# A six-layer local-attention kernel: steps as functions in a written-out order, and another use of two PSUM banks

## The edit

Each step becomes a function of an iteration and a group, and each engine's body is a list of calls. Queries and keys of a group are turned one after the other in bank 3. Bank 4 (`FA`) takes the output product, now in two halves, and the layer norm; bank 7 (`FB`) keeps gates, hidden and contraction. The layer norm and gates still serve sequence i-2, the contraction and new state now i-3.

```diff
+VLAG = 3
+AHEAD = 1
+FA, FB = 4, 7
-            for i in range(4):
+            for i in range(-2, 4):
                 body(i, i % 2)
-            with eng.Fori(4, ITERS, 2) as i:
+            with eng.Fori(4, ITERS - 2 * AHEAD, 2) as i:
 # TensorE
+            def turn(i, g, q):
+                pe.wait_ge(S["qn_set"], 2 * done(i, g) - 1 + q)
+                if q == 0:
+                    wait(pe, "kz_set", done(i, g, 1))
+                else:
+                    pe.wait_ge(S["qT_set"], done(i, g))
+                for a in range(PR):
+                    for t in range(TT):
+                        c = (t * 2 + q) * GC + a * P
+                        last = pe.transpose(PS[:, 3, a * N + t * P:a * N + (t + 1) * P], qn[:, g % 2, c:c + P], ident[:, :])
+                last.then_inc(S[("tq_mm", "tk_mm")[q]], 1)
+            def project_out(f, p, half):
+                if half == 0:
+                    pe.wait_ge(S["o_set"], NG * f + 2)
+                    wait(pe, "f_xm", f)
+                else:
+                    pe.wait_ge(S["o_set"], NG * f + 4)
+                for c in range(NG * half, NG * half + NG):
+                    last = pe.matmul(PS[:, FA, 0:N], wo[:, c, :], oT[:, p, c, :], start=(c == 0), stop=(c == 2 * NG - 1))
+            def body(i, p):
+                variance(i - 2)
+                turn(i - 1, 3, 1)
+                values(i, 0, p)
+                turn_probs(i - 1, 2)
+                scores(i - 1, 3)
+                project(i, 1, p)
+                weigh(i - 1, 1, 1 - p)
+                contract(i - 3)
+                turn(i, 0, 0)
+                values(i, 1, p)
+                turn(i, 0, 1)
+                project(i, 2, p)
+                scores(i, 0)
+                weigh(i - 1, 2, 1 - p)
+                project_out(i - 1, 1 - p, 0)
+                turn(i, 1, 0)
+                turn_probs(i - 1, 3)
+                turn(i, 1, 1)
+                gates(i - 2)
+                values(i, 2, p)
+                project(i, 3, p)
+                last_gate(i - 2)
+                scores(i, 1)
+                linear(i - 2)
+                turn_probs(i, 0)
+                weigh(i - 1, 3, 1 - p)
+                turn(i, 2, 0)
+                last_linear(i - 2)
+                values(i, 3, p)
+                turn(i, 2, 1)
+                project_out(i - 1, 1 - p, 1)
+                scores(i, 2)
+                turn_probs(i, 1)
+                project(i + 1, 0, 1 - p)
+                centre(i - 1, 1 - p)
+                turn(i, 3, 0)
+                weigh(i, 0, p)
 # ScalarE
+            def body(i, p):
+                squares(i, 0)
+                centred_squares(i - 2)
+                take_queries(i - 1, 3)
+                take_outputs(i - 1, 0, 1 - p)
+                take_keys_T(i - 1, 3)
+                take_probs(i - 1, 2)
+                take_values(i, 0, p)
+                guess_norms(i, 0)
+                squares(i, 1)
+                guess_deviation(i - 2)
+                take_outputs(i - 1, 1, 1 - p)
+                take_queries(i, 0)
+                exponentials(i - 1, 3)
+                take_keys_T(i, 0)
+                take_values(i, 1, p)
+                guess_norms(i, 1)
+                squares(i, 2)
+                finish_norm(i - 2)
+                take_outputs(i - 1, 2, 1 - p)
+                exponentials(i, 0)
+                take_queries(i, 1)
+                take_probs(i - 1, 3)
+                take_keys_T(i, 1)
+                guess_norms(i, 2)
+                take_values(i, 2, p)
+                squares(i, 3)
+                gelu(i - 2)
+                take_outputs(i - 1, 3, 1 - p)
+                take_queries(i, 2)
+                take_probs(i, 0)
+                exponentials(i, 1)
+                take_keys_T(i, 2)
+                take_values(i, 3, p)
+                guess_norms(i, 3)
+                lead_weight(i + 1, 1 - p)
+                take_probs(i, 1)
+                lead_state(i + 2, p)
+                exponentials(i, 2)
 # VectorE
+            def body(i, p):
+                rotate_sin(i, 0)
+                gated(i - 3, 1)
+                sum_squares(i, 0)
+                row_max(i - 1, 3)
+                rotate_cos(i, 1)
+                rotate_sin(i, 1)
+                sum_squares(i, 1)
+                row_sum(i - 1, 3)
+                scale_centred(i - 2)
+                row_max(i, 0)
+                rotate_cos(i, 2)
+                new_state(i - 3, 1 - p)
+                rotate_sin(i, 2)
+                sum_squares(i, 2)
+                row_sum(i, 0)
+                take_gates(i - 2)
+                take_last_gate(i - 2)
+                rotate_cos(i, 3)
+                rotate_sin(i, 3)
+                gated(i - 2, 0)
+                row_max(i, 1)
+                sum_squares(i, 3)
+                row_sum(i, 1)
+                residual(i - 1, 1 - p)
+                row_max(i, 2)
+                row_sum(i, 2)
+                rotate_cos(i + 1, 0)
 # GpSimd
+            def body(i, p):
+                rotate(i, 0)
+                inverse_norms(i, 0)
+                apply_norms(i, 0, 0)
+                apply_norms(i, 0, 1)
+                rotate(i, 1)
+                normalise_probs(i - 1, 3)
+                inverse_norms(i, 1)
+                apply_norms(i, 1, 0)
+                apply_norms(i, 1, 1)
+                split_weight(i, p)
+                rotate(i, 2)
+                normalise_probs(i, 0)
+                inverse_norms(i, 2)
+                apply_norms(i, 2, 0)
+                apply_norms(i, 2, 1)
+                rotate(i, 3)
+                normalise_probs(i, 1)
+                inverse_norms(i, 3)
+                apply_norms(i, 3, 0)
+                apply_norms(i, 3, 1)
+                split_state(i + 2, p)
+                normalise_probs(i, 2)
```

More of the change, by code:

```diff
@@ L220, in sweep @@
         def sweep(eng, body):
-            for i in range(4):
+            for i in range(-2, 4):
                 body(i, i % 2)
-            with eng.Fori(4, ITERS, 2) as i:
+            with eng.Fori(4, ITERS - 2 * AHEAD, 2) as i:
                 body(i, 0)
                 body(i + 1, 1)
-            for i in range(ITERS, ITERS + 2):
+            for i in range(ITERS - 2 * AHEAD, ITERS + 3):
                 body(i, i % 2)
@@ L335, in place @@
                     sp.dma_start(pT[d0:d0 + n, k, slab, :], pc[r:r + n, k, w, :]).then_inc(S[f"moved{k}"], 16)
-            def iteration(i, l, slot):
+            for i in range(ITERS):
+                l, b = i // B, i % B
                 for g in range(NG):
-                    if live(unit(i, g, 2)[0]):
-                        place(i, g)
-                if l is not None:
-                    sp.wait_ge(S["split_lo"], B + i + 1)
[L343 to L357, removed]
+                    place(i, g)
+                    if l and (b, g) == (0, 0):
+                        sp.wait_ge(S["f_y"], B * l)
+                        load_wo(l)
+                    if l and (b, g) == (1, 2):
+                        sp.wait_ge(S["f_am"], 2 * B * l)
+                        load_w1(l)
+                        sp.wait_ge(S["f_y2"], B * l)
+                        load_w2(l)
+                if i + B + 2 < (DEPTH + 1) * B:
+                    sp.wait_ge(S["split_lo"], B + i + 1)
+                    load_piece((i + B + 2) // B % DEPTH, b + 2 & (B - 1), i % 2)
             o_t = out.rearrange("b (t p) d -> p (b t) d", p=P)
@@ L445, in trail_state @@
                                    ALU.subtract).then_inc(S["xl_set"], 1)
[L447 to L496, removed]
@@ new lines, in rotate @@
+            def rotate(i, g):
+                if not live(i):
+                    return
+                hd = DH // 2
+                s4 = t1[:, g % 2].rearrange("p (u d) -> p u d", d=DH)
+                r4 = t2.rearrange("p (u d) -> p u d", d=DH)
+                pool.wait_ge(S["t2_set"], done(i, g))
+                pool.tensor_tensor(s4[:, :, 0:hd], s4[:, :, 0:hd], r4[:, :, hd:DH], ALU.add)
+                pool.tensor_tensor(s4[:, :, hd:DH], s4[:, :, hd:DH], r4[:, :, 0:hd], ALU.add).then_inc(S["add_set"], 1)
@@ new lines, in inverse_norms @@
+            def inverse_norms(i, g):
+                if not live(i):
+                    return
+                k, n = g % 2, done(i, g)
+                pool.wait_ge(S["over_set"], n)
+                pool.tensor_tensor(ssm[:, k, :], over[:, k, :], tiny[:, :], ALU.add).then_inc(S["ssm_set"], 1)
+                pool.wait_ge(S["ssm_set"], n)
+                pool.wait_ge(S["guess_set"], n)
+                pool.tensor_tensor(newton[:, 0, :], guess[:, k, :], guess[:, k, :], ALU.mult).then_inc(S["nw1_set"], 1)
+                pool.wait_ge(S["nw1_set"], n)
+                pool.tensor_tensor(newton[:, 1, :], newton[:, 0, :], ssm[:, k, :], ALU.mult).then_inc(S["nw2_set"], 1)
+                pool.wait_ge(S["nw2_set"], n)
```

(217 more changed lines are left out.)

352 lines of the change are left out of this document (102 added, 250 removed).

## What the kernel has to compute

```python
def attn_layer(x, Wqkv, qs, ksc, Wo):            # 16 heads of 64
    q, k, v = split(x @ Wqkv)
    q, k = l2norm(q) * qs, l2norm(k) * ksc
    q, k = rotary(q, scale), rotary(k, 1 / scale)
    out = local_attention(q, k, v)               # windows of 32, each with the one before, softmax
    return out @ Wo

def ffn_layer(x, g, bln, W1, b1, W2, b2):
    xn = (x - mu) / jnp.sqrt(var + 1e-05) * g + bln
    a, gate = jnp.split(xn @ W1 + b1, 2, -1)     # 341 each
    return a * gelu(gate) @ W2 + b2

for i in range(6):
    x = attn_layer(shift_tokens(x), ...) + x
    x = ffn_layer(shift_tokens(x), ...) + x
return x0 + attention(layernorm(x0)) + x         # x starts as layernorm(x0)
```

## Baseline

| what | value |
|---|---|
| time, median of 3 runs | 2322.07 us (2321.7 to 2324.05) |
| profiled execution: its time, its span | 2318.85 us, 2317.0 us |
| granted TensorE clock, mean | 0.989 |
| TensorE busy | 1963.2 us (85%) |
| VectorE busy | 1580.4 us (68%) |
| ScalarE busy | 1577.6 us (68%) |
| GpSimd busy | 1457.7 us (63%) |

### Profiler output for the unedited kernel

The page is one execution under the profiler, slowest core; times in us unless marked ns, Lnnn a source line. Parts: engine busy times, 40 slices in busy tenths (PEclk is TensorE's granted clock), DMA queues, the critical chain, the costliest instruction groups (busy, mean ns, idle before and its releaser), DMA issues. The chain is left out here.

```text
span 2317.0 us, 54663 instructions
## 1 busy us (share of the span) xinstructions
PE 1963.2 (85%) x18114; PEld 1514.6 (65%) x18114; DVE 1580.4 (68%) x2298; ACT 1577.6 (68%) x3136; POOL 1457.7 (63%) x2211
## 2 busy tenths in 40 slices
PE   3999987888888888888888888888888888888885
PEld 2777765666666666666666666666666666666663
DVE  4777756677767767676767767676767767676762
ACT  3666656776767777676767777676767777676762
POOL 3232328776767767676767767676767767676760
PEclk9999999999999999999999999999999999999997
DMA  3000000111111111111111111111111111111111
GB/s 86 8 4 7 4 8 23 34 31 31 29 35 44 28 30 29 31 38 38 29 32 28 28 48 29 31 29 29 38 41 28 28 30 29 49 29 30 29 26 27
DMA packets 153855, 69.87 MB, mean 30 GB/s; under 512 B 39605, under 2 KB 152771, under 8 KB 153795
## 3 DMA queue, kind: packets, MB, share of 16 engines
q1 hardware_dynamic: 153794, 69.17, 11.9%
HBM read 19.77 MB, written 1.05 MB: 9 GB/s over the span
## 5 line engine op out<-in xcount | busy, mean ns | idle before, releaser
L488 POOL TENSOR_TENSOR arena<-arena,rn 128x512 f32<-128x512 f32 x384 | 393.0, 1045 | 25.5
L466 POOL TENSOR_TENSOR arena<-arena 128x512 f32<-128x512 f32 x192 | 245.2, 1277 | 244.7 <-DVE arena L859 244.6
L614 ACT ACTIVATE arena<-PS 128x512 f32<-128x512 f32 x384 | 217.9, 594 | 199.4 <-PE PS L1021 191.2
L457 POOL TENSOR_TENSOR arena<-arena,rinv 128x512 f32<-128x512 f32 x192 | 200.5, 1044 | 241.3 <-DVE rinv L847 241.3
L857 DVE TENSOR_TENSOR arena<-PS,rot 128x1024 f32<-128x1024 f32 x192 | 235.2, 1225 | 107.5 <-ACT arena L614 68.8
L467 POOL TENSOR_TENSOR arena<-arena 128x512 f32<-128x512 f32 x192 | 243.8, 1270 | 0.0
L1055 PE MATMUL PS<-ident,arena 128*128 128x128 f32 x1536 | 213.8, 277 | 28.3 <-POOL arena L488 24.7
L1110 PE MATMUL PS<-pT,arena 128*64 128x160 f32 (+1 forms) x3072 | 231.6, 293 | 4.0 <-DMA pT<-pc 4.0
L859 DVE TENSOR_TENSOR arena<-PS,rot 128x1024 f32<-128x1024 f32 x192 | 233.2, 1215 | 0.0
L861 DVE TENSOR_REDUCE ss<-arena 128x16 f32<-128x1024 f32 x192 | 232.2, 1209 | 0.0
L1110 PEld LDWEIGHTS PS<-pT,arena 128*64 128x64 f32 x3072 | 184.9, 137 | 48.7 <-issue 44.2
(11 more groups left out here) (147 smaller groups left out, 4725.3 us busy)
## 6 DMA issues: line engine op xcount, KB each, us to landing
pT<-pc SPq DMA_DIRECT2D x1152, 32.0 KB, 1.9
w_raw<-in_L_ffn_Wqkv SPq DMA_DIRECT2D x56, 192.0 KB, 2.6
pT<-pc SPq DMA_DIRECT2D x576, 16.0 KB, 1.8
wo<-in_L_ffn_Wo SPq DMA_DIRECT2D x6, 512.0 KB, 3.7
w<-in_L_ffn_W SPq DMA_DIRECT2D x6, 341.0 KB, 3.3
sk<-xT SPq DMA_DIRECT2D x2, 512.0 KB, 6.3
result<-x_tok SPq DMA_DIRECT2D x4, 256.0 KB, 2.8
x_tok<-in_L_attn_x SPq DMA_DIRECT2D x1, 896.0 KB, 5.5
```

Of the source, the lines that this page charges most:

```text
L457: pool.tensor_tensor(p2, p2, rinv[:, k, :].unsqueeze(2).to_broadcast([P, TT * HG, 2 * WIN]), ALU.mult).then_inc(S["pn_set"], 1)
L466: pool.tensor_tensor(s4[:, :, 0:hd], s4[:, :, 0:hd], r4[:, :, hd:DH], ALU.add)
L488: pool.tensor_tensor(dst, src, norm.to_broadcast([P, TT, HG, DH]), ALU.mult).then_inc(S["qn_set"], 1)
L614: act.activation(sq[:, t * 512:(t + 1) * 512], PS[:, t, :], ACT.Square).then_inc(S["sq_set"], 1)
```

## Forecast, written ahead of the run

TensorE was taken to bound the loop; gains of 10.6 + 19.5 less 8 us made 22.1 us in ten iterations, 106 us over 48, so 2215 us, range 2110 to 2330.

## Timing with the edit

The edit saved 9.5% of the run time.

The changed kernel takes 2102.18 us (median of 4 runs, 2100.67 to 2106.52) against 2322.05 us for the kernel before, a ratio of 0.9055 with a 95% interval of 0.9039 to 0.9070: 220 us less. The profiled execution has a span of 2098.9 us at a mean granted clock of 0.991 (before 0.989), so the clock does not explain the gain.

The account below looks back on a forecast made before the run.

Parts of the forecast that it names:

- TensorE bounds the loop and its waits are what can be won: Loop, 1000 to 1400 us: TensorE busy 342.8 of 400 us, others 280 to 288; its waits total 55.5 us in ten iterations.
- half of the wait for probabilities and three quarters of three others: TensorE's waits in ten iterations: half of 21.2 us goes, and three quarters of 10.6, 10.2 and 5.2 us.
- 8.3 us of the rest: Waits left standing in ten iterations: 4.3 us for normalised queries and keys, 4.0 us on nothing named.
- TensorE's idle time is all there is to win: Loop: no arithmetic removed, every engine keeps its work; only TensorE's idle time, about 5.7 of 40 us an iteration, is winnable.
- The 0.2 us for each group that the shared bank would cost: Query and key turns: keys wait for ScalarE's 0.59 us query copy; charged 0.2 us a group, 8 us in ten iterations.
- the second bank lets the output product and the layer norm run beside the feed-forward part: Output product and layer norm: with the written-out order, three quarters of the 10.6, 10.2 and 5.2 us waits go, 19.5 us.
- The way to the other side: Four tied queues: old waits only move, 0.59 us query copy exposed in 192 groups, adding 113 us, 2435 us; slower chance 0.21.

## Review

### Why the prediction had the mechanism right and the size wrong

The kernel went from 2322 to 2102 us, a gain of 220 us; forecast were 2215 us, a gain of 106 us, with a lower bound of 2110 us.

**The main cause.** TensorE bounds the loop, and the change fills its standing time with products that were already there: an iteration falls from 39.88 to 35.28 us, with unchanged work. The order of the steps and the use of the banks do it together. With the new order and the old banks the kernel took 2205 us (116 us less than before); with the new banks and the old order 2379 us (58 us more); with both 2102 us (220 us less). So the new use of the banks (queries and keys sharing one bank, and a second bank for output product and layer norm) costs 58 us in the old order and is worth 103 us in the new one.

**That TensorE bounds the loop and its waits are what can be won** was right in the main. The busy times of the three other engines stayed within 6 us, and TensorE's waits named by the trace fell from 5.5 to 1.8 us in an iteration.

**That half of the wait for probabilities and three quarters of three others (the value product's, the layer norm's and the hidden product's) would go, and 8.3 us of the rest stay**, is the step that failed. All six named waits went, 55.5 us in ten iterations, where this step let 30.1 go. I had cut them by fractions that rested on no row. (The 5.2 us booked for the hidden product are the wait of the product behind it, the contraction, for the hidden values.) What came in their place is 17.8 us in ten iterations, 14.2 of it a wait that I did not foresee, for the probabilities that DMAs place: the old order had it only once in the whole run, 4.0 us. The net is 37.7 us in ten iterations where I had 22.1. With the 7.5 us of busy time below it makes 45.2, against 46.0 us measured.

**That TensorE's idle time is all there is to win** was too low as well. TensorE's busy time in an iteration fell from 342.77 / 400 of 39.88, 34.2 us, to 378.97 / 400 of 35.28, 33.4 us, for the same instructions. That is 0.75 us or 36 us over the run, and the idle time gave 3.86 us or 185 us; together 221 us. Some standing time was thus most likely booked as busy. The Trainium skill, Perfetto Trace Analysis, section Identifying the Most-Contended Engine, says that matmul busy time is no good measure of how close a kernel is to its limit, since matmuls are pipelined, and puts the share of weight loads beside it. The trace agrees: 5.7 of 39.88 us were idle, and the iteration fell by 4.6 us while 1.85 us are still idle, 6.45 us together and so more than the idle time had promised; the share of weight loads over the span went from 65% to 72%.

**The 0.2 us for each group that the shared bank would cost** was about right: the named wait is 0.09 us, and with the standing time that the starts of the instructions show, but no named wait, it is about 0.18 us, an estimate from one iteration. The cost is not spread over the groups: where value products stand between the two turns it is 0 to 0.22 us, where only the turned probabilities do it is 0.51 us, 0.34 of them a named wait. Its reason, that a product stands between the two turns, is confirmed. With the keys turned right behind the queries, and everything else as changed, the kernel took 2284 us, 182 us more, and TensorE waited 3.5 us in an iteration for the query copy. In the first group queries and keys start 1.38 us apart with or without the values between; the values cost nothing there. The Trainium skill, Perfetto Trace Analysis, section Matmuls, has independent products rotate through different banks so that copying one out overlaps the next. The trace agrees where nothing stands between (sharing one bank alone, in the old order, took 64 us more), and shows two uses of one bank at about 0.18 us for a group when another bank's product stands between them.

**That the second bank lets the output product and the layer norm run beside the feed-forward part** holds, but its worth lies in part elsewhere. In the old order it brought 6 us at most. In the new one it gives TensorE two pieces of work to put where it would wait for GpSimd's normalised queries. With the old use of the banks in the new order those two places stood open for 0.63 and 1.74 us; in the changed kernel the contraction and half of the output product stand there. Running the output product in one late piece instead reopened one gap (1.37 us) and took 31 us more, as the wait for the DMAs shrank by 0.91 us at the same time.

**The way to the other side**, an exposed query copy in each of 192 groups with the old waits only moved, is half real in the old order: with all of the new banks there TensorE waited for the copy in each group, 1.0 us, but most old waits went behind it, and the time was 2379 us, not 2435. In the order that was written the copy is a named wait in one group of four.

What stays open: the 72 us between the new kernel with the output product in one piece (2133 us) and the new order with the old banks (2205 us). There one bank also forces contraction, new state, variance and centring into other places, and these were not moved one by one. That the contraction fills the first gap is read from the two timelines, not run alone. The 116 us of the order alone stand for the lists of all four engines and of the queue that issues the DMAs together; which of these lists brings how much was not run.

### What to carry to other kernels

When one engine bounds a loop and its waits have other engines' work behind them, list what it can do in each wait, by length, and write the order so that each hand-over (here 1.38 us from the start of one turn to the start of the next in a shared bank) has an independent piece inside it; then match the copying engine's order to it. Judge a bank, a buffer or a cut by the pieces it sets free for those gaps: the same banks were worth -58 us in one order and 103 us in the other. And for a size, start from the sum of the named waits (here 266 us over the run, of which the full change won 220 and the order alone 116), and take off only what you can name: the new wait that comes next, here the DMAs behind the probabilities, and not a fraction that no row supports.

### What the runs showed that was not expected

One piece of the order alone did not bring the gain. Forming the values between the turns in the old order, with ScalarE's copy of the queries ahead of that of the values, took 59 us off (2379 to 2320 us), as much as the new banks had cost there; nothing shows that the two must be equal. The wait for the query copy went down from 40.2 to 10.3 us in 400, and small waits of 5 to 14 us at five other places kept the rest.

A filler taken from one place is partly paid back at another: with the output product in one late piece, 1.34 us of new wait came with 0.91 us less of the DMA wait. The half that moved now stands between turning group 0's probabilities and weighing with them, and of the two DMA waits in an iteration the one at that place is gone. With the turns back to back it was not so; the DMA wait rose from 1.42 to 1.8 us in an iteration. The sum of named waits is therefore no sum of independent terms.

Named waits and busy shares miss some standing time. TensorE's 18114 instructions were busy 51 us less in the changed kernel, and the keys of group 0 start 0.22 us late without a wait that the trace names.
